# A new order of calls on all engines of an attention and expert kernel, with other filler counts

**Profiler page.** How to read it: one execution, slowest core, us unless ns; L and a number is a source line. 1 busy time by engine, 2 the same in 40 slices (tenths; PEclk the granted TensorE clock), 3 DMA queues, 4 the chain that set the end, 5 groups by cost and what they waited for, 6 DMA issues and landing times.

```text
span 104.7 us, 2820 instructions; the slowest of 8 cores (102.0 to 104.7 us)
## 1 busy us (share of the span) xinstructions
PE 96.5 (92%) x1104; PEld 66.7 (64%) x1104; DVE 71.3 (68%) x220; ACT 44.2 (42%) x89; POOL 45.6 (44%) x77
## 2 busy tenths in 40 slices
PE   5969799999999999999999999999999998939990
PEld 4748378677789876767886736645536565616780
DVE  2558878989497896796776623263283999988551
ACT  4102651542755136208815799807406663520000
POOL 6930804970207663962002110224903999990000
PEclk9999999999999999999999999999999999995899
DMA  3889930000000000000540750000410091002002
GB/s 49 131 277 315 317 135 0 9 0 6 3 6 0 0 6 0 0 6 0 125 106 7 169 135 6 0 0 13 109 29 0 3 266 34 0 0 75 0 6 75
DMA packets 2479, 6.34 MB, mean 61 GB/s; under 512 B 449, under 2 KB 1218, under 8 KB 2274
## 3 DMA queue, kind: packets, MB, share of 16 engines
q1 hardware_dynamic: 2466, 6.16, 21.9%
HBM read 4.76 MB, written 0.41 MB: 49 GB/s over the span
## 4 chain that ended last, share of the span: by engine, by line
PE 66%; POOL 11%; DVE 8%; DMA 5%; issue 5%; SPq 1%; ACT 1%; DVEq 0%
PE ps L871 8%; PE ps L721 6%; POOL hidden_part L514 6%; PE ps L738 5%; PE ps L699 5%; DMA x_in<-x 5%; PE ps L658 5%; PE ps L859 3%; PE ps L882 3%; PE ps L773 2%; POOL down_part L505 2%; PE ps L860 2%; PE ps L631 2%; PE ps L618 2%; POOL down_part L500 2%
## 5 line engine op out<-in xcount | busy, mean ns | idle before, releaser
L1209 ACT ACTIVATE hidden<-ps,params 128x512 f32<-128x512 f32 x24 | 15.4, 684 | 10.5 <-PE ps L860 8.6
L658 PE MATMUL ps<-filler 128*128 128x256 bf16 x70 | 12.8, 311 | 1.1 <-DVE filler L1322 1.1
L871 PE MATMUL ps<-hidden,stage 128*96 128x512 f32 x24 | 11.5, 595 | 0.0
L859 PE MATMUL ps<-in_a,up_a 128*128 128x512 f32 x24 | 11.1, 463 | 0.0
L1152 ACT ACTIVATE probs<-ps 128x768 f32<-128x768 f32 x8 | 6.5, 811 | 10.3 <-PE ps L721 10.3
L514 POOL CAST hidden_part<-hidden 128x512 fp32r<-128x512 f32 x9 | 8.7, 989 | 4.4 <-ACT hidden L1209 4.4
L658 PEld LDWEIGHTS ps<-filler 128*128 128x128 bf16 x70 | 7.5, 114 | 3.3 <-DVE filler L1322 1.0
L860 PE MATMUL ps<-in_b,up_b 128*128 128x512 f32 x24 | 9.5, 394 | 0.0
L1570 DVE TENSOR_TENSOR hidden_part<-hidden,hidden_part 128x512 fp32r<-128x512 f32 x9 | 8.8, 1008 | 0.7 <-POOL hidden_part L514 0.7
L479 POOL TENSOR_TENSOR in_lo<-h2T,in_a 128x256 fp32r<-128x256 f32 x4 | 2.9, 731 | 12.8 <-ACT in_a L1193 12.8
L462 POOL TENSOR_TENSOR gn_rstd<-gn_var,minus_half 96x1 f32<-96x1 f32 x4 | 2.3, 564 | 13.9 <-DVE gn_var L1381 13.9
(11 more groups left out here) (176 smaller groups left out, 209.3 us busy)
## 6 DMA issues: line engine op xcount, KB each, us to landing
mix_rows<-mix_dram SPq DMA_DIRECT2D x2, 768.0 KB, 5.9
stage<-w_a SPq DMA_DIRECT2D x1, 768.0 KB, 7.4
stage<-w_b SPq DMA_DIRECT2D x1, 768.0 KB, 9.6
stage<-w_down SPq DMA_DIRECT2D x1, 576.0 KB, 10.2
params<-w_params SPq DMA_DIRECT2D x1, 316.0 KB, 5.3
x_in<-x SPq DMA_DIRECT2D x1, 288.0 KB, 5.0
in_b<-in_a SPq DMA_DIRECT2D x4, 64.0 KB, 2.0
in_b<-in_lo SPq DMA_DIRECT2D x4, 64.0 KB, 2.3
```

Source lines behind the costliest of these rows:

```text
L658: pe.matmul(ps[:, bank, 0:FILL], filler[:, :], filler[:, :].unsqueeze(1).broadcast_to([128, FILL // 128, 128]), start=True, stop=True)
L859: pe.matmul(up_bank(t, n), up_a[:, e, cols], in_a[t][:, :], start=False, stop=False)
L871: pe.matmul(down_ps[e % 2], down_w[:, e, cols], hidden[done % HB][:, :], start=c == 0, stop=c == CH - 1).then_inc(down_done, 1)
L1209: act.activation(hidden[done % HB][:, :], up_bank(t, n), ACT.Gelu, bias=up_bias[:, n:n + 1])\
```

**Old kernel.**

| | before |
|---|---|
| median of 3 runs | 105.66 us (105.63 to 107.44) |
| profiled execution, its own time | 106.42 us |
| its span, slowest core (core 0) | 104.7 us |
| spans of the other seven cores | 102.0 to 102.8 us |
| granted clock, core 0 / others | 0.983 / 0.995 to 1.0 |
| PE busy | 96.5 us (92%) |
| DVE / POOL / ACT busy | 71.3 / 45.6 / 44.2 us |
| filler matmuls (L658) | 70, 12.8 us busy |
| share of the chain of waits: PE / POOL / DVE | 66% / 11% / 8% |

**Task.**

```python
x = x + window_attention(group_norm(x))        # 8x8 windows, 12 heads of 8, softmax
t = x.reshape(B, 256, 96)
t = t + linear_attention(layer_norm(t))        # feature map t+1 or exp(t), sums over an image's tokens, gauss mask
h = layer_norm(t)
probs = softmax(h @ gate_w + gate_b)           # 4 experts, the best 2 kept and renormalised
y_e = gelu(h @ w1[e] + b1[e]) @ w2[e] + b2[e]  # 96 -> 384 -> 96, exact gelu
t = t + sum_e masked[e] * y_e                  # every expert is computed for every token
```

**Patch.** No call is added or taken out and no function is changed: the lists of all five engines are put in another order, and the calls that issue fillers have other places and counts, 65 filler matmuls in place of 70. On GpSimd, `round_down(1)`, `rest_down(1)`, `round_down(2)`, `rest_down(2)` and `round_down(3)` move from among the `round_hidden` calls to places ahead of them, and `rest_down(0)` moves from the third image's time to behind `ln2_rstd_of(2)`. On TensorE the attention of the last image, the up and the down products of both tiles are interleaved otherwise. The diff without parts of TensorE's middle and without ScalarE's and most of VectorE's list, which are reordered in the same way:

```diff
--- before.py
+++ after.py
@@ -397,8 +397,8 @@
                 sp.dma_start(out[:, FP + h * NP:FP + (h + 1) * NP, :], out_sb[1][:, h * NP:(h + 1) * NP, :])\
                     .then_inc(out_stored, 16)
 
+            move_weights()
             move_high(0)
-            move_weights()
             move_low(0)
             store_mix(0)
             load_mix(0)
@@ -520,63 +520,63 @@
                 pool.tensor_tensor(g_exp[:, pairs, :], euler[:, :].rearrange("p (n e) -> p n e", e=NE),
                                    g_shift[:, pairs, :], ALU.pow).then_inc(g_exp_ready, 1)
 
+            clear_values(0)
             clear_maxima(0)
             consts_first()
-            clear_maxima(1)
-            clear_values(0)
             consts_late()
             gn_rstd_of(0)
+            clear_maxima(1)
+            clear_values(1)
             gn_rstd_of(1)
-            clear_values(1)
             round_weights(0, 0)
-            round_weights(0, 1)
-            round_weights(0, 2)
             gn_rstd_of(2)
             round_weights(1, 0)
-            round_weights(2, 0)
             round_weights(1, 1)
             round_weights(1, 2)
             round_weights(1, 3)
+            round_weights(2, 0)
             rest_weights(1, 0)
-            round_weights(2, 1)
             rest_weights(1, 1)
+            round_weights(0, 1)
+            round_weights(0, 2)
             rest_weights(1, 2)
+            round_weights(0, 3)
             ln1_rstd_of(0)
             gn_rstd_of(3)
-            round_weights(0, 3)
             round_down(0)
-            rest_down(0)
+            round_weights(2, 1)
+            round_weights(2, 2)
             rest_weights(1, 3)
             ln1_rstd_of(1)
             ln2_rstd_of(0)
+            rest_in(0)
             rest_weights(0, 0)
-            rest_in(0)
             rest_weights(0, 1)
             rest_weights(0, 2)
             rest_weights(0, 3)
             ln1_rstd_of(2)
-            round_weights(2, 2)
             ln2_rstd_of(1)
             rest_in(1)
             ln1_rstd_of(3)
             ln2_rstd_of(2)
+            rest_down(0)
             rest_in(2)
+            round_down(1)
+            rest_down(1)
+            round_down(2)
+            rest_down(2)
             ln2_rstd_of(3)
             rest_in(3)
             exp_gate_late(1)
+            round_down(3)
             round_hidden(1, 0)
-            round_down(1)
             round_hidden(1, 1)
             round_hidden(1, 2)
             round_hidden(1, 3)
             round_hidden(1, 4)
-            rest_down(1)
-            round_down(2)
             round_hidden(1, 5)
-            rest_down(2)
             round_hidden(1, 6)
             round_hidden(1, 7)
-            round_down(3)
             round_hidden(1, 8)
             rest_down(3)
 
@@ -925,108 +925,106 @@
                 last.then_inc(final_ready, 1)
 
             filler_there()
-            busy_until_shifted(0,  12)
+            busy_until_shifted(0,  11)
             x_transpose(0)
             busy_until_shifted(0,  5)
             gdif(0)
-            busy_until_shifted(0,  2)
+            busy_until_shifted(0,  4)
             gvar(0)
+            x_transpose(1)
+            busy_until_shifted(0,  8)
+            gdif(1)
             busy_until_shifted(0,  1)
-            x_transpose(1)
-            busy_until_shifted(0,  9)
-            gdif(1)
             k_proj(0)
+            gvar(1)
             q_proj(0)
-            gvar(1)
-            v_proj(0)
+            busy_until_shifted(0,  5)
             scores_of(0, 0)
             q_proj(1)
-            busy_until_shifted(0,  4)
+            k_proj(1)
+            x_transpose(2)
             max_transpose(0, 0)
-            x_transpose(2)
             scores_of(0, 1)
             shifted_scores(0, 0)
-            k_proj(1)
             gdif(2)
-            busy_until_scores(2,  3)
+            v_proj(0)
+            gvar(2)
+            scores_of(1, 0)
+            v_proj(1)
             max_transpose(0, 1)
-            gvar(2)
+            q_proj(2)
+            shifted_scores(0, 1)
             pv(0, 0)
-            shifted_scores(0, 1)
-            scores_of(1, 0)
-            q_proj(2)
-            pv(0, 1)
-            v_proj(1)
+            busy_until_scores(3,  1)
             k_proj(2)
             max_transpose(1, 0)
-            oT2(0)
+            pv(0, 1)
             scores_of(1, 1)
             shifted_scores(1, 0)
+            oT2(0)
+            v_proj(2)
...
             h2_transpose(1)
-            busy_until_shifted(7,  2)
+            kv(2)
             max_transpose(3, 1)
-            h1_transpose(2)
             gate(1)
-            busy_until_shifted(7,  1)
+            busy_until_experts(4)
             shifted_scores(3, 1)
-            busy_until_experts(1)
-            kv(2)
             pv(3, 0)
-            busy_until_experts(1)
+            busy_until_experts(4)
             pv(3, 1)
             busy_until_experts(8)
             oT2(3)
             attn_sum(2)
-            busy_until_experts(1)
             mix_transpose(0)
             y0(3)
             attn_times_proj(2)
@@ -1034,58 +1032,58 @@
             fold(2)
             up(0, 1)
             y1(2)
+            up(0, 2)
             h1_transpose(3)
-            up(0, 2)
+            up(0, 3)
             kv(3)
             down(0, 0)
+            down(0, 1)
             h2_transpose(2)
-            up(0, 3)
-            down(0, 1)
+            down(0, 2)
             gate(2)
+            attn_sum(3)
             up(0, 4)
-            attn_sum(3)
+            attn_times_proj(3)
             up(0, 5)
-            attn_times_proj(3)
+            fold(3)
+            down(0, 3)
+            y1(3)
+            down(0, 4)
             up(0, 6)
-            fold(3)
             up(0, 7)
-            y1(3)
-            down(0, 2)
-            down(0, 3)
+            down(0, 5)
+            h2_transpose(3)
             up(0, 8)
+            gate(3)
+            down(0, 6)
             up(0, 9)
-            h2_transpose(3)
-            down(0, 4)
-            gate(3)
-            down(0, 5)
             up(0, 10)
-            up(0, 11)
-            down(0, 6)
             down(0, 7)
             down(0, 8)
+            up(0, 11)
             down(0, 9)
             down(0, 10)
             up(1, 0)
             up(1, 1)
             up(1, 2)
             mix_transpose(1)
+            down(0, 11)
             up(1, 3)
-            down(0, 11)
             up(1, 4)
+            down_split(1, 0)
             up(1, 5)
-            down_split(1, 0)
+            down_split(1, 1)
             up(1, 6)
-            down_split(1, 1)
             up(1, 7)
             down_split(1, 2)
+            down_split(1, 3)
             up(1, 8)
             up(1, 9)
-            down_split(1, 3)
             up(1, 10)
-            final(0)
+            up(1, 11)
             down_split(1, 4)
             down_split(1, 5)
-            up(1, 11)
+            final(0)
             down_split(1, 6)
             down_split(1, 7)
             down_split(1, 8)
...
@@ -1711,34 +1709,34 @@
             copy_fold(3)
             residual2(3)
             ln2_moments(3)
+            mix_expert(0, 0)
             norm2(3)
-            mix_expert(0, 0)
+            mix_expert(0, 1)
+            add_expert(0, 1)
             copy_gate(3)
             gate_shift(1)
-            mix_expert(0, 1)
+            mix_expert(0, 2)
             gate_softmax(1)
             gate_compare(1)
             gate_rank(1)
             gate_shares(1)
             copy_mix(1)
-            add_expert(0, 1)
             rest_hidden(1, 0)
-            mix_expert(0, 2)
             rest_hidden(1, 1)
             rest_hidden(1, 2)
             add_expert(0, 2)
+            rest_hidden(1, 3)
             mix_expert(0, 3)
-            add_expert(0, 3)
-            rest_hidden(1, 3)
             rest_hidden(1, 4)
             rest_hidden(1, 5)
+            add_expert(0, 3)
             rest_hidden(1, 6)
             rest_hidden(1, 7)
             mix_expert(1, 0)
+            mix_expert(1, 1)
             rest_hidden(1, 8)
+            add_expert(1, 1)
             finish_tile(0)
-            mix_expert(1, 1)
-            add_expert(1, 1)
             mix_expert(1, 2)
             add_expert(1, 2)
             mix_half(0)
```

More of the change, by code:

```diff
@@ L931, in _ @@
             gdif(0)
-            busy_until_shifted(0,  2)
+            busy_until_shifted(0,  4)
             gvar(0)
+            x_transpose(1)
+            busy_until_shifted(0,  8)
+            gdif(1)
             busy_until_shifted(0,  1)
-            x_transpose(1)
-            busy_until_shifted(0,  9)
-            gdif(1)
             k_proj(0)
+            gvar(1)
             q_proj(0)
-            gvar(1)
-            v_proj(0)
+            busy_until_shifted(0,  5)
             scores_of(0, 0)
             q_proj(1)
-            busy_until_shifted(0,  4)
+            k_proj(1)
+            x_transpose(2)
```

(162 more changed lines are left out.)

**Effect.** Change in run time: -2.8%.

| | before | after |
|---|---|---|
| median | 105.66 us (105.63 to 107.44; a fourth execution took 108.02) | 102.7 us (102.54 to 102.99) |
| ratio, with 95% interval | | 0.9724 (0.9682 to 0.9767) |
| profiled execution, its own time | 106.42 us | 102.83 us |
| its spans, all cores | 102.0 to 104.7 us | 99.9 to 100.2 us |
| granted clock, lowest core | 0.983 | 1.0 |

Executions in which a whole die ran slower, or that took over 1.5% more than the fastest of their kernel, are left out of every comparison. Between 105.65 us, what 105.63 and 105.66 us give, and 102.7 us lie 2.95 us. Of these, 2.1 us are on every core (quickest core 102.1 us before, 99.95 us after, medians over executions); the rest is that the slowest core now lies 0.3 to 0.9 us behind the quickest, and lay 1.5 to 3.2 us behind it before.

What follows compares the result with a forecast made beforehand. The prediction took GpSimd to set the expert tail's pace before and TensorE to bound it after: 105.66 - 1.8 - 0.7 - 1.0 - 0.5 + 1.0 = 102.7 us, range 101.0 to 104.7 us.

Steps and rivals of the forecast that it cites:

- the tail's gain is TensorE's own idle time: Expert tail: with the weight work off the chain TensorE bounds it, gaining 1.8 us plus about 0.7 us of smaller stops.
- the 3.9 us of weight work on the chain: Expert tail: three GpSimd weight operations, 1.46, 1.24 and 1.16 us, leave the chain of waits; not itself the gain.
- the gain comes from the weight work's place: Expert tail: GpSimd does the weight work while it still waits in the tile before, ending TensorE's 1.80 us stop.
- five fillers fewer make the middle 0.5 us shorter: Middle: five filler matmuls fewer, 0.11 us each, save 0.5 us.
- about 1.0 us of new waiting ahead of the last image's second transpose: Before h2_transpose(3): 1.8 us of matmuls against 2.8 us needed, weight work just ahead of the last power; 1.0 us lost.
- 1.0 us from the clock of the slowest core: Tail behind the stop: matmuls at 0.43 instead of 0.23 us, about 1.4 us more on this core; 1.0 us gained back.
- the strongest rival: Last power delayed 2 to 3 us, thinner filler opens middle stops, clock falls, tail gain outweighed: 107 us; no separate chance given.

**Why the prediction was right, and where its parts were not.**

The main cause of the gain: TensorE's stop of 1.80 us ahead of expert 2 in the expert tail is gone. GpSimd made it, by rounding the down weights of experts 1 and 2 between the hidden tiles that the split matmuls wait for. With nothing but five of these weight calls moved into GpSimd's idle time, the way from the second gate transpose to the last expert's float32 down products fell from 15.7 to 13.9 us, the stop to 0.4 us, the quickest core from 102.1 to 100.6 us, and the kernel took 104.59 us against 105.56 and 106.26 us. The other lists have a share of their own. With the whole change but these five calls put back, that way was 14.9 us, the stop had become two of 1.01 and 0.47 us, the quickest core was at 101.25 us, and the kernel took 103.64 us against the change's 102.7 us.

So of the 2.1 us that every core gained, the weights' place holds 1.3 to 1.5 us and the other lists hold 0.65 to 0.85 us. In the measured time, which is that of the slowest core, the order is the other way round: the other lists alone gave 2.3 us and the weights alone 1.3 us. With the other lists the slowest core lay 0.5 to 1.1 us behind the quickest, with the weights alone 1.7 to 2.8 us. Why the cores lie closer with the other lists is not shown.

The time forecast, 102.7 us, was met, and that was partly luck. The terms were off in opposite directions: 0.5 us too much gain in the tail and 0.5 us for fillers that gave nothing, against 1.0 us of waiting of which at most 0.2 us came; the middle gained 0.2 us that was not forecast.

- Step: the tail's gain is TensorE's own idle time, 1.8 us and 0.7 us of small stops, and not the 3.9 us of weight work on the chain. Right in kind, 0.5 us too large: the tail lost 2.0 us (15.7 to 13.7 us), since a stop of 0.47 us at expert 1 came in its place.
- Step: the gain comes from the weight work's place. Half right. Moved alone it shortens the two stretches behind the first gate transpose by 1.4 us (41.2 to 39.8 us); the whole change shortens them by 2.2 us. The other lists bring 1.0 us even with the weights at their old place. The prediction gave them nothing in the tail.
- Step: five fillers fewer make the middle 0.5 us shorter. Wrong. From the first k projection to the first gate transpose, where all five were, both kernels took 46.0 us. Nine fillers taken out of the kernel before left 45.8 to 46.0 us there: TensorE waits at those places for VectorE's results, and a filler removed becomes a wait. Worse, the clock then fell to its lower level behind the wait on seven of eight cores of the profile.
- Step: about 1.0 us of new waiting ahead of the last image's second transpose, because only 1.8 us of matmuls stand ahead of it where the layer norm needs 2.8 us, and because the weight work runs before the last power. Wrong: the transpose waited 0.16 us at most. The 2.8 us were right: from the end of `y1(3)`, the matmuls that the layer norm's input needs, at 67.23 us to the transpose at 70.04 us on core 3. But two down products and two up products stand in the gap, and they take 2.7 us (67.23 to 69.90 us), not 1.8 us. The weight work played no part: put back to its old place in the changed kernel, it left the same wait of 0.16 us. In the change GpSimd ends it at 66.1 us, 2.5 us before its power for this layer norm is asked for. That the weight work can hold up the power is real, though: moved alone in the kernel before, it made the power start at 68.61 instead of 67.97 us and the middle stretch grew by 0.4 us. The change avoids this since ScalarE's `round_in(2)`, on which GpSimd's call ahead of the weight work waits, is earlier.
- Step: 1.0 us from the clock of the slowest core. Right in kind; the size depends on the executions compared. On core 0 of the profile seven matmuls of 512 columns behind the 1.8 us stop started 0.34 to 0.43 us apart in place of 0.23 us, 1.15 us up to the last expert's float32 products (16.85 against 15.7 us) and 1.4 us with these. Before, 19 of 56 core executions had a granted clock under 0.99, after it 0 of 32. With 16 fillers put into the stop and nothing else changed, the work behind the stop started as late and the quickest core stayed at 102.0 us, but in three of four executions no core was under 0.99, and their median was 104.34 us against 105.56 and 106.26 us. So, by these few executions, about 1.6 us of the time before was neither work nor waiting but what a stop did to the clock of some core. In the change the distance of the slowest core gives 0.85 us by 105.65 us and 1.4 us by the median of seven, 106.26 us. Late input has a share in it that was not separated.
- Step: the strongest rival, a slow stretch in the middle behind thinner filler, 107 us. It did not happen in this change, but the kernel without nine fillers showed it (26.7 to 27.4 in place of 25.5 us behind the wait, on seven of eight cores).

The Trainium skill, page "TensorE: Matmul & The Clock Gate", section "What's actually happening", calls the throttled state the default that activity releases, with 1.2 and 2.4 GHz as the levels. The traces agree: matmuls of 512 columns start 0.43 us apart at the lower level and 0.23 us apart at the upper. In the tail and in the middle the lower level came behind a wait of TensorE, and with 16 fillers in the wait's place all eight cores of the profile kept the upper one.

GpSimd's roundings of the hidden tiles also became quicker. In the groups of the page, before and then after, nine each (busy us, mean ns):

```profile
L514 POOL CAST hidden_part<-hidden 128x512 fp32r<-128x512 f32 x9 | 8.7, 989 | 4.4 <-ACT hidden L1209 4.4
```

```profile
L514 POOL CAST hidden_part<-hidden 128x512 fp32r<-128x512 f32 x9 | 6.5, 728 | 8.7 <-ACT hidden L1207 4.6
```

Both parts of the change have a share: the nine took 8.2 us with the weight work moved alone and 7.5 us with the other lists alone. VectorE's subtractions for the same tiles went from a mean of 1,008 to 904 ns. The Trainium skill's page "GPSIMD Engine Reference", section "Specifications", says that both engines share their SBUF interfaces and contend where VectorE has two SBUF inputs, as this subtraction has. The traces fit that if fewer of the two fall together now, but no run here took one engine away alone.

What stays open: how much of the other lists' 1.0 us belongs to which call, and what keeps the cores closer together after the change. A kernel made of the old front and the new tail took 104.22 us, but it had a new wait of 1.1 us for the gate's shares, so it does not tell. Its slowest core lay 0.7 to 2.0 us behind the quickest, and that of a kernel with the weights moved and the front's new lists 0.5 to 2.0 us, so no part of the lists is singled out.

**What to carry to other kernels.**

Look for auxiliary work in an engine's list between calls that another engine waits for, and move it to where that engine idles; then check what stands right behind the new place, here a power that was held up by 0.64 us until the input it follows was made earlier too. Fillers at a wait cost nothing here and were no saving when taken out. Before a transpose is called late, add up the matmuls that stand ahead of it from their measured distances: 2.7 us read as 1.8 us made a whole term of this forecast. When all cores run one program, a stop that drops the clock on some core in some executions is paid by the measured time even where most cores never show it, so count clocks over cores and executions, not in one trace.

**What the runs showed of the hardware beyond the forecast.**

In the kernel before 19 of 56 core executions had a clock under 0.99. Where it fell is known from the profile: on core 0 behind the stop of 1.80 us; the other seven cores made the same stop and kept their clock. With stops of 1.0 and 0.5 us and the same work around them no core of 32 was under 0.99. Elsewhere a shorter wait went with it: 0.8 us ahead of a transpose in the middle, where the two groups of fillers were gone, on all cores but one. At the kernel's start it also happened. Three cores of the kernel with the weights moved alone, TensorE's timeline at the second image's input, core 7:

```profile
7.24 0.65 PE L594 MATMUL ps<-ident,x_in 128*96 128x128 f32 x2 [1.02 <-DMA x_in<-x]
7.68 2.13 PE L658 MATMUL ps<-filler 128*128 128x256 bf16 x9
```

core 5:

```profile
7.10 0.43 PE L594 MATMUL ps<-ident,x_in 128*96 128x128 f32 x2 [0.78 <-DMA x_in<-x]
7.37 1.15 PE L658 MATMUL ps<-filler 128*128 128x256 bf16 x9
```

and core 3:

```profile
7.58 0.43 PE L594 MATMUL ps<-ident,x_in 128*96 128x128 f32 x2 [1.26 <-DMA x_in<-x]
7.84 1.15 PE L658 MATMUL ps<-filler 128*128 128x256 bf16 x9
```

The same nine fillers took 2.13 us behind a wait of 1.02 us, and 1.15 us behind waits of 0.78 and 1.26 us; on core 0 they took 2.13 us behind one of 0.41 us. The slow stretch put 1.0 us on a core's end, but the length of the wait alone does not tell which core it hits, and what does is open. The transpose that waits for this input started between 5.9 and 7.6 us over the cores of all profiles, and from the start of the last matmul group to the end of the span a core took 3.0 us as a rule but 4.45 to 4.75 us on a few: both go straight into the slowest core's time, and no order of calls was shown to change them.
